# Second attention: where in a slot ScalarE empties the shared work bank

## The edit

In ScalarE's slot the emptying of the bank moves from behind the second exponential (t = 1) to behind the first (t = 0). Nothing else is changed.

```diff
@@ -1724,7 +1724,7 @@
                                                         accum_out=den[g % 2][:, i, t:t + 1])
                             if t % 2:
                                 last.then_inc(probs1_ready, 1)
-                            if t == 1:
+                            if t == 0:
 
                                 for event in waiting:
                                     use(event, b, uses, before)
```

## The computation

```python
q = (x @ Wq + bq).reshape(B, N, 16, 8)
k = (y @ Wk + bk).reshape(B, M, 16, 8)      # M = 154
v = (y @ Wv + bv).reshape(B, M, 16, 8)
attn = softmax(einsum('bnhd,bmhd->bhnm', q, k) / sqrt(8))
out = einsum('bhnm,bmhd->bnhd', attn, v).reshape(B, N, 128)
h = relu(out @ W1 + b1)
return h @ W2 + b2                          # added to x; then layernorm, router, experts
```

## Baseline

| | |
|---|---|
| time before, median of 3 runs | 848.47 us (845.2 to 854.07) |
| profiled execution: its own time, its span | 843.69 us, 841.9 us |
| mean granted TensorE clock | 0.965 of full speed |
| busy share PE, DVE, ACT, POOL | 91%, 71%, 64%, 54% |
| exponentials of the second attention (L1722) | 256, from 448.1 to 613.9 us |
| ACT idle before them | 34.3 us, 34.2 of it for DVE's scan (L1801) |

### Profiler output for the unedited kernel

How to read it: one execution, slowest core, us unless ns; L and a number is a source line. 1 busy time by engine, 2 the same in 40 slices (tenths; PEclk the granted TensorE clock), 3 DMA queues, 4 the chain that set the end, 5 groups by cost and what they waited for, 6 DMA issues and landing times.

```text
span 841.9 us, 13566 instructions
## 1 busy us (share of the span) xinstructions
PE 763.4 (91%) x4169; PEld 568.9 (68%) x4169; DVE 600.5 (71%) x1444; ACT 538.0 (64%) x1656; POOL 456.1 (54%) x556
## 2 busy tenths in 40 slices
PE   8898999898997988999996888887988998999997
PEld 7776675676674766777775656565656676768785
DVE  2566758758665775868766868787757995888785
ACT  1357655646643564555557876867658886778885
POOL 0335544454443674666677876765547532556464
PEclk9779999999999999999996999999899999899999
DMA  9500000300000215333250000000000003122220
GB/s 221 187 1 1 1 2 1 102 1 1 3 1 2 77 49 169 118 107 121 93 210 1 1 1 2 1 2 1 1 0 2 1 1 109 45 64 75 62 75 27
DMA packets 18785, 40.80 MB, mean 48 GB/s; under 512 B 2656, under 2 KB 9056, under 8 KB 18336
## 3 DMA queue, kind: packets, MB, share of 16 engines
q1 hardware_dynamic: 16688, 36.81, 13.3%
q10 hardware_dynamic: 2032, 3.20, 1.5%
HBM read 38.76 MB, written 1.25 MB: 48 GB/s over the span
## 4 chain that ended last, share of the span: by engine, by line
PE 47%; DVE 23%; ACT 11%; POOL 8%; issue 8%; DMA 1%; POOLq 0%; SPq 0%; DVEq 0%; ACTq 0%
POOL h_lo L1435 7%; PE psum L503 5%; PE psum L505 5%; PE psum L504 5%; ACT probs L1722 5%; PE psum L1070 4%; PE psum L1107 3%; PE psum L2157 2%; PE psum L1160 2%; PE psum L2159 2%; PE psum L2158 2%; PE psum L1086 2%; DVE neg_max L1801 2%; PE psum L1078 2%; DVE h_lo L2297 2%
## 5 line engine op out<-in xcount | busy, mean ns | idle before, releaser
L1722 ACT ACTIVATE probs<-psum,neg_max 128x154 f32<-128x154 f32 x256 | 96.6, 399 | 34.3 <-DVE neg_max L1801 34.2
L1435 POOL TENSOR_TENSOR h_lo<-h,h_hi 128x512 fp32r<-128x512 f32 x68 | 87.7, 1291 | 49.7 <-ACT h_hi L1378 49.5
L680 ACT ACTIVATE probs<-psum,neg_max 128x150 f32<-128x150 f32 x256 | 94.9, 391 | 25.9 <-DVE neg_max L815 25.9
L2297 POOL TENSOR_TENSOR h_lo<-h,h_hi 128x512 fp32r<-128x512 f32 x40 | 54.0, 1350 | 57.8 <-ACT h_hi L2246 57.6
L553 POOL TENSOR_TENSOR rests<-probs,rden 128x88 f32<-128x88 f32 x64 | 21.4, 334 | 97.2 <-DVE rden L843 97.1
L2395 DVE TENSOR_TENSOR h<-psum,shares 128x512 f32<-128x512 f32 x80 | 54.0, 685 | 20.0 <-ACT psum L2236 18.8
L1596 POOL TENSOR_TENSOR probs<-probs,rden 128x512 f32<-128x512 f32 x64 | 66.7, 1042 | 0.0
L555 POOL TENSOR_TENSOR probs<-probs,rden 128x512 f32<-128x512 f32 x64 | 66.6, 1041 | 0.0
L1400 ACT ACTIVATE psum<-psum 128x512 f32<-128x512 f32 x64 | 37.2, 582 | 42.9 <-PE psum L505 42.3
L815 DVE TENSOR_REDUCE neg_max<-psum 128x2 f32<-128x300 f32 x128 | 54.5, 463 | 11.3 <-PE psum L505 9.4
L1801 DVE TENSOR_REDUCE neg_max<-psum 128x2 f32<-128x308 f32 x128 | 54.8, 470 | 10.2 <-PE psum L1948 9.8
(11 more groups left out here) (262 smaller groups left out, 2281.9 us busy)
## 6 DMA issues: line engine op xcount, KB each, us to landing
shares<-share_dram SPq DMA_DIRECT2D x32, 512.0 KB, 3.7
shares<-share_dram SPq DMA_DIRECT2D x20, 256.0 KB, 3.4
raw<-in_w SPq DMA_DIRECT2D x2, 2048.0 KB, 11.4
raw<-in_w SPq DMA_DIRECT2D x1, 3264.0 KB, 13.2
share_first<-share_dram SPq DMA_DIRECT2D x8, 256.0 KB, 3.3
x_tok<-in_x SPq DMA_DIRECT2D x4, 256.0 KB, 14.1
act<-share_dram SPq DMA_DIRECT2D x4, 256.0 KB, 3.6
out<-x_tok SPq DMA_DIRECT2D x4, 256.0 KB, 3.0
```

Of the source, the lines that this page charges most:

```text
L680: last = nc.scalar.activation(probs[g % 2][:, head, t, :], scores0[t][:, h, :], ACT.Exp, bias=neg_max[g % 2][:, head, t:t + 1], accum_out= ...
L1435: nc.gpsimd.tensor_tensor(h0_lo[e % SPLITS][:], h0[e % 2][:], h0_hi[e % SPLITS][:].bitcast(F32), ALU.subtract)\
L1722: last = nc.scalar.activation(probs1[g % 2][:, i, t, :], scores[i % 2][:, t, 0:CTX], ACT.Exp, bias=neg_max[g % 2][:, i, t:t + 1], accum_ou ...
L2297: engine.tensor_tensor(h1_lo[u % 4][:], src[u % 4][:], h1_hi[u % 4][:].bitcast(F32), ALU.subtract)\
```

## Expected

The prediction took the waits for the emptied bank, and ACT's own waits for the product, as what matters. Its terms, 2.3 + 2.3 - 1.1, made 3.5 us less: 845.5 us, range 839 to 852.

## Timing with the edit

New time over old: 0.9933, so faster.

| | before | with the change |
|---|---|---|
| median of 15 runs each | 845.92 us (839.23 to 854.07) | 840.3 us (834.39 to 845.29) |
| ratio, 95% interval | | 0.9933 (0.9913 to 0.9953) |
| profiled execution: its own time, its span | 843.69 us, 841.9 us | 834.39 us, 832.6 us |
| start of the first exponential of the second attention | 448.06 us | 443.96 us |
| from there to the first exponential of its last slot | 164.69 us | 159.16 us |

The change makes the kernel 0.67% faster, 5.6 us by the ratio (4.0 to 7.4). In the profiled pair 5.5 us of the 9.3 us between the spans lie in the second attention; 4.1 us lie ahead of it, where the two programs are the same. From the start of its last slot to the end of the span the two agree within 0.4 us (229.1 and 229.5 us).

A forecast was written before the change was run, and what follows sets the result against it.

The forecast's parts named there:

- The Q ring: Q slots, 2.76 us a turn: one exponential less could take 0.38 us off; with PE close behind, about 0.25 us.
- three slots of three chunks: Q slots: about 0.25 us won in each of three slots in three chunks, 2.3 us in all.
- The hidden layer and XN: First hidden layer's product and XN's: each emptied one exponential earlier, 0.38 us each in three chunks, 2.3 us won.
- the first K slots: First K slot: kf already waited 0.18 us for PE; the exponential behind ends 0.37 later, three chunks, 1.1 us lost.
- nothing is lost at Q3: Where Q3 is emptied: ACT's 1.41 us wait is followed by slack before the next scan, so no loss.
- The fear of 11.4 us: All 30 event slots: awaited emptying holds one exponential back, 0.38 us each, about 860 us; slower by over 1%: 0.08.

## Review

### Why the prediction was right, and where two of its terms were not

A slot (g, i) is one head; each of the four chunks has 16. Q0 to Q3, K0, W1a, W1b and XN name the side products that all pass through one shared PSUM bank. A slot's length runs from its first exponential to that of the next slot.

The main cause: the shared PSUM bank is emptied one exponential (0.37 us) earlier, and in thirteen slots of the second attention that shortens the chain of waits. These slots lose 3.94 us in sum, found alike in two traces of the kernel with the change. With the emptyings of the hidden layer (W1a, W1b) and of the norm's transpose (XN) moved alone, six of the slots lost 2.18 us; with all others moved and these left, the other seven lost 1.73 us.

The kernel was timed at 0.9933 of before (0.9913 to 0.9953, 5.6 us), and on another occasion at 0.9945 (0.9916 to 0.9975, 4.7 us). The forecast was 3.5 us less, 845.5 us in a range of 839 to 852, with a change of under 1% either way as the likeliest case; 840.3 us lies inside. The way and the rough size were right; the slots show the sum 0.4 us larger than forecast. The first timing lies 1.7 us above the slots, which are just outside its interval of 4.0 to 7.4 us, and that rest stays open; the second agrees with them. The range says little by itself: it also holds 845.92 us, the time of no change at all. And 3.5 us off the 848.47 us known then is 845.0, not 845.5.

- The Q ring (ACT's emptying, DVE's, PE's next product, ACT's again) was said to go from 2.76 us to about 0.25 us less, PE's part being close behind. It went to 2.52 us. With the emptying behind the fourth exponential it was 3.50 us, full price for two exponentials, and with the emptying ahead of the first it stayed at 2.53 while ACT waited 0.35 us for PE. So the bound under it was rightly named, with one addition: DVE's own four operations of a slot take 2.46 us and are nearly as long.
- That this holds in three slots of three chunks, 2.3 us, failed: it holds in two. The slot in which Q0 is emptied, (3,1), took 2.85 us with and without the change in chunks 1 and 2 of the first pair of traces, and 3.45 us in chunk 0. In chunk 1 ACT's emptying starts within 0.05 us of the end of PE's product in either kernel, and PE starts that product behind its own transposes, not behind an emptying by ACT; with the change ACT only waits for it (0.35 us). The term measured 1.39 us.
- The hidden layer and XN at 0.38 us each in three chunks, 2.3 us, held: 1.08 + 1.11 = 2.19 us, and 2.18 with these three emptyings moved alone. No slot behind them was longer, save where the clock had fallen.
- That the first K slots would each lose 0.37 us, 1.1 us in all, failed: they lost nothing. The forecast took it from a kf (ACT's emptying of K) that waited 0.18 us for PE, but that row came from a stretch just behind a fall of the granted clock to 0.57 (486 to 490 us). In the next chunk, at full clock, kf starts right behind the second exponential before, and right behind the first with the change:

```profile
534.15 0.78 PE L1907 MATMUL psum<-ctx_all,wk 96*128 96x154 f32 x4
...
535.01 0.38 ACT L1722 ACTIVATE probs<-psum,neg_max 128x154 f32<-128x154 f32 x1
...
535.37 0.67 ACT L1675 ACTIVATE kf<-psum,cols 128x154 f32<-128x154 f32 x2
```

```profile
528.13 0.78 PE L1907 MATMUL psum<-ctx_all,wk 96*128 96x154 f32 x4
...
528.61 0.39 ACT L1722 ACTIVATE probs<-psum,neg_max 128x154 f32<-128x154 f32 x1 [0.23 <-DVE neg_max L1801]
...
528.99 0.66 ACT L1675 ACTIVATE kf<-psum,cols 128x154 f32<-128x154 f32 x2
```

  Before, PE's product of the keys ended 0.44 us ahead of kf (534.93), more than the one exponential that was taken away; with the change 0.08 us are left (528.91).
- That nothing is lost at Q3, where ACT waits, held at full clock (3.35 us in both kernels in chunks 2 and 3, and 3.45 with the change against 3.44 in the second trace of before in chunk 1). The wait of 1.41 us that the forecast read there belongs to the same fall of the clock; at full clock it is 0.47 us before and 0.84 with the change. In the first chunk the slot even won 0.36 us, which the forecast had not: there ACT had no wait, and PE's next product (L1907) had stood 1.40 us for DVE's subtraction, 1.03 with the change. That slot lies at half clock in every trace, so what it would win at full clock isn't shown.
- The fear of 11.4 us from an exponential held back in all 30 emptyings didn't come true in any: no slot at full clock got longer by more than 0.03 us.

The errors, 0.9 us too much for Q against 1.1 us of cost that wasn't there and 0.36 us of gain not foreseen, nearly cancelled. That the sum came so close to 3.94 us is luck in part.

The clock matters for the profiled pair: 1.7 us of that pair's 5.5 us in this stage are the balance of half-clock stretches that came otherwise in the next two traces. In this stage every slice of 1 us that lies wholly inside such a stretch has a granted clock of 0.50, and outside it 1.00: 1.2 GHz or 2.4 GHz. The Trainium skill, "TensorE: Matmul & The Clock Gate", Part 1, names the same two levels ("K is binary"), which these slices bear out. It also says that the count of slow matmuls at a kernel's start is run-variable for one kernel. The traces show the like in mid-kernel: three falls in one trace of the changed kernel where another has none. The Trainium skill's "Perfetto Trace Analysis", Optimizing Tensor Performance, Matmuls, advises independent matmul groups to rotate through different PSUM banks, so that an evacuation overlaps the next group. Here the side products share one bank, and the waits of PE for its emptying (3.4 and 2.3 us behind the hidden layer's) remain; no run here tried a second bank.

### What to carry to other kernels

Where several engines pass one buffer round, list for each slot (one turn of the loop) what ends last, and count as gain only the slots in which the moved operation leads, up to the next bound; here a step of 0.37 us gave 0.37, 0.24 or nothing. Take the rows for such a count from stretches at full clock and check each against the same slot of another chunk. For effects under half a per cent lay the traces side by side slot by slot: twelve timed runs that spread over 6 to 13 us couldn't tell 2 us from nothing, while slots agreed to 0.03 us.

### What the runs showed of the hardware

Slots at full clock repeat to 0.01 to 0.03 us between traces and kernels, so the spread of the times comes from elsewhere. In the traces most of it lies ahead of this stage: with the same instructions up to there, its first exponential came between 441.94 and 451.07 us in eight traces, while from the start of its last slot to the end of the span all took 229.1 to 230.7 us.

In the stage itself the granted clock is what visibly differed. Every trace began it at half clock, for about 13 to 21 us, and behind that showed none to three falls in about 140 us, most of 4 us at a mean of 0.57 to 0.61 and three of 7 to 8 us. A fall in chunk 1 or 2 made slot (3,1) 0.4 to 0.9 us longer, and the one at 486 us cost 1.13 us over two slots. In the four traces with falls in both chunks 1 and 2, before and changed kernels alike, they came at slots (2,2) and (2,3) of either chunk, 44 to 45 us apart.
